# Rows of the normalised array at 4,160 bytes in place of 4,112, in a GNN layer with a mixture of experts

**Profiler page.** The page is one execution under the profiler, slowest core; times in us unless marked ns, Lnnn a source line. Parts: engine busy times, 40 slices in busy tenths (PEclk is TensorE's granted clock), DMA queues, the critical chain, the costliest instruction groups (busy, mean ns, idle before and its releaser), DMA issues.

```text
span 2689.9 us, 51044 instructions
## 1 busy us (share of the span) xinstructions
PE 2354.8 (88%) x14017; PEld 2071.3 (77%) x14018; DVE 1801.3 (67%) x5348; ACT 1101.6 (41%) x1696; POOL 1161.3 (43%) x1329
## 2 busy tenths in 40 slices
PE   3999999999999999367777777867669999999997
PEld 3888888888888888366666666766569999999996
DVE  8666666666666665266767776767647777777775
ACT  3222223222223222265656665656324444444443
POOL 5555555545555554223333323323324444444443
PEclk9999999999999999678889898889879999999998
DMA  5444445555555555578888888878644577677540
GB/s 186 128 133 133 137 136 143 149 144 151 152 150 149 150 149 134 138 246 180 207 180 185 206 197 180 196 183 192 167 77 82 122 158 161 145 163 149 106 76 5
DMA packets 182985, 405.19 MB, mean 151 GB/s; under 512 B 74410, under 2 KB 89454, under 8 KB 182634
## 3 DMA queue, kind: packets, MB, share of 16 engines
q0 software_dynamic: 83248, 206.89, 33.3%
q1 hardware_dynamic: 99706, 197.94, 28.3%
HBM read 249.76 MB, written 227.80 MB: 178 GB/s over the span
## 4 chain that ended last, share of the span: by engine, by line
PE 69%; DMA 12%; issue 9%; DVE 5%; POOL 3%; ACT 1%; POOLq 0%; SPq 0%; DVEq 0%; ACTq 0%
PE hp L1466 32%; PE pu L1624 10%; DMA acc_t<-acc,where_t 9%; PE agg L1484 5%; PE pu L1626 4%; PE tp L1612 3%; PE dp L1650 2%; PE tg L1651 2%; PE tg L1650 2%; PE dp L1651 2%; POOL listed L642 2%; PE dp L1566 1%; DVE x L1154 1%; PE tp L1530 1%; DMA listed<-tok,place_idx 1%
## 5 line engine op out<-in xcount | busy, mean ns | idle before, releaser
L1466 PE MATMUL hp<-w_hi,aggT_hi 128*128 128x512 f32 x1264 | 404.6, 401 | 0.0
L1624 PE MATMUL pu<-up_hl,x_hi 128*128 x1680 | 401.5, 336 | 0.6 <-DVE h_t L1412 0.6
L1466 PE MATMUL hp<-w_hi,aggT_lo 128*128 128x512 f32 x1264 | 397.4, 396 | 0.0
L1466 PE MATMUL hp<-w_lo,aggT_hi 128*128 128x512 f32 x1264 | 397.3, 396 | 0.0
L1626 PE MATMUL pu<-up_hl,x_lo 128*128 x1680 | 374.1, 223 | 0.0
L1626 PEld LDWEIGHTS pu<-up_hl,x_lo 128*128 128x128 f32 x1680 | 322.8, 192 | 0.0
L1624 PEld LDWEIGHTS pu<-up_hl,x_hi 128*128 128x128 f32 x1680 | 317.2, 189 | 1.1 <-issue 1.1
L602 POOL DMA_INDIRECT acc_t<-acc,where_t x79 | 88.7, 1123 | 476.1 <-DVE minus_mean L1163 378.2
L741 POOL DMA_INDIRECT out<-sum_t,put x105 | 168.1, 1601 | 281.7 <-DVE w_two L1389 198.8
L1466 PEld LDWEIGHTS hp<-w_lo,aggT_hi 128*128 128x128 f32 x1264 | 237.8, 188 | 57.7
L1466 PEld LDWEIGHTS hp<-w_hi,aggT_lo 128*128 128x128 f32 x1264 | 237.6, 188 | 57.3
(11 more groups left out here) (225 smaller groups left out, 5566.9 us busy)
## 6 DMA issues: line engine op xcount, KB each, us to landing
acc<-result SPq DMA_DIRECT2D x79, 520.0 KB, 5.1
x_in<-in_x SPq DMA_DIRECT2D x79, 512.0 KB, 3.5
normed<-xn SPq DMA_DIRECT2D x78, 512.0 KB, 3.2
out<-z_t SPq DMA_DIRECT2D x78, 512.0 KB, 6.0
up_raw<-in_up SPq DMA_DIRECT2D x38, 136.0 KB, 4.8
src_keys<-in_keys SPq DMA_DIRECT2D x79, 64.0 KB, 2.9
w_raw<-in_w SPq DMA_DIRECT2D x8, 512.0 KB, 9.8
second_d<-first SPq DMA_DIRECT2D x1, 4096.0 KB, 13.1
```

Of the source, the lines that this page charges most:

```text
L1466: mm = pe.matmul(out_ap[:, c0:c1], left, right[:, c0:c1], start=s, stop=e)
L1624: pe.matmul(to, x_hi[:, u, d, :], own, start=d == 0 and i == 0, stop=False, skip_group_check=True)
```

**Timings so far.**

| what | value |
|---|---|
| time, median of 3 (lowest to highest) | 2714.71 us (2711.35 to 2717.97) |
| profiled execution: its own time, its span | 2691.64 us, 2689.9 us |
| busy in the span: TensorE, VectorE, GpSimd, ScalarE | 88%, 67%, 43%, 41% |
| chain of waits: TensorE, DMA, issue, VectorE | 69%, 12%, 9%, 5% |
| in that chain, the gather `acc_t<-acc,where_t` | 9% |
| DMA: packets, bytes, under 512 B | 182985, 405.19 MB, 74410 |
| TensorE, busy tenths in 40 slices | `3999999999999999367777777867669999999997` |
| DMA, the same | `5444445555555555578888888878644577677540` |

**Reference program.**

```python
def gnn(x, W, a, src, dst):
    h = x @ W
    al, ar = h @ a[0, :d], h @ a[0, d:]
    e = exp(-leaky_relu(al[src] + ar[dst], 0.1))
    rowsum = segment_sum(e, src, N)
    h_prime = segment_sum(e[:, None] * h[dst], src, N)
    return elu(h_prime / (rowsum[:, None] + 1e-5))

def ffn(x, ...):
    scores = softmax(x @ gate_w + gate_b)
    weights, indices = top_k(scores, 2)
    routed_all = swiglu(x, rw1, rb1, rw2, rb2, rw3, rb3)          # 8 experts
    routed = sum(weights[..., None] * take_along_axis(routed_all, indices))
    shared = swiglu(x, sw1, sb1, sw2, sb2, sw3, sb3).mean(0)      # 2 experts
    return shared + routed

x = x + gnn(layernorm(x), W, a, src, dst)
x = x + ffn(layernorm(x), ...)
```

**Change tried.** A row of `normed` becomes 1,040 values (4,160 bytes, 65 times 64) in place of 1,028 (4,112 bytes). The tile `chosen` grows from 4 to 16 values a token, so that the store of the weights writes 64 bytes a row in place of 16; the twelve values more are zeros, cleared once by a new `memset` ahead of the routing stage. The buffer `rows_t` of the expert stage, its `memset` and the gather into it grow with the row. To make room, `ids` becomes a view of `in_class`, which is no longer used by then.

```diff
-XR = D + 4
+XR = D + 16
...
-                chosen = tile(route, "chosen", [P, GROUP, 4])
+                chosen = tile(route, "chosen", [P, GROUP, XR - D])
...
-                ids = tile(route, "ids", [P, P], i32)
+                ids = in_class[:, 0:2, :].rearrange("p i c -> p (i c)").bitcast(i32)
...
             dve.wait_ge(S["wmm_done"], CH)
+            order.done(dve.memset(chosen[:, :, :], 0.0))
             for i in range(4):
                 table_low(i)
```

**Predicted.** The prediction took TensorE to bound the expert stage and a chain of engines mostly the routing stage. A gain of at most 6 us, likelier 3, with clearing costing well under 1 us, gave 2712 us, range 2685 to 2726.

**Outcome.** The edit cost 1.9% of the run time.

| | before | after |
|---|---|---|
| time, median of 4 | 2713.03 us (2710.29 to 2717.97) | 2764.02 us (2761.77 to 2766.12) |
| ratio, 95% interval | | 1.0186 (1.0168 to 1.0204) |
| profiled execution: its own time, its span | 2691.64, 2689.9 us | 2763.95, 2762.2 us |
| mean time from one group's late gather (below) to the next group's | 40.06 us | 44.11 us |

The changed kernel is 1.9% slower.

The account below looks back on a forecast made before the run.

Parts of the forecast that it names:

- late gather: Routing stage: the gather of acc behind a group's four scatters into `listed`; VectorE waits for it 19 times, 97.3 us.
- VectorE's wait for the late gathers: Routing stage: 97.3 us over 19 waits ended by DMA, the only sizeable time a lighter store could give back.
- the change leaves them as they are: Routing stage: delays put down to the scatters of token numbers into `listed`, which the change was said not to alter.
- scatters "alone": End of the routing stage: two scatters alone, with little other traffic, were said to take 12.46 and 13.74 us.
- the aligned tile store: Store of each normalised tile: a tenth quicker, 0.3 of 3.2 us, shortening 19 or 20 late gathers; at most 6 us, likelier 3.
- the 64-byte weights: Routing-weight stores: four times the bytes might delay the next stores 0.5 us in each of 20 groups, about 2725 us.
- partly written blocks of `normed`: Routing stage: if these lengthen the scatters' delay, up to 97 us would go; chance one in six.

**Why the prediction was wrong.**

**The main cause.** The longer rows of `normed` pushed `listed`, which lies behind it in HBM, 479,232 bytes further on, and at that place the scatters of 4-byte token numbers hold up the DMA behind them longer. With the place alone changed, and rows and weights as before, the time rose by a ratio of 1.0181 (1.0161 to 1.0201); the change itself gave 1.0186 (1.0168 to 1.0204). With rows and weights changed and the place kept it was 0.9988 (0.9971 to 1.0006), and with only the arrays behind `listed` moved 0.9996 (0.9984 to 1.0009). The kernel with the place alone changed and the one with rows and weights alone changed were timed together: the gather of `acc` that follows a group's four scatters took 17.4 us in the first and 14.7 in the second, and the stretch from the first scatter to the last 788.7 us and 736.9. In the changed kernel itself that gather took 17.8 us, and VectorE waited 159.5 us for gathers where the profile of before has 14.1 and 97.3; that profile is of an execution quicker than the timed ones, so this difference is somewhat too large.

**Right: where time could be won or lost.** The prediction named VectorE's wait for the late gathers, 97.3 us, as the only sizeable time that a lighter store could give back, and put it down to the scatters into `listed`. With the scatters writing no list that wait was 2.5 us where it had been 159.5 in the changed kernel. As the most that could be won, 97 us was too low: the stretch from the first scatter to the last then took 600.5 us, 127.6 less than the 728.1 of before.

**Wrong: "the change leaves them as they are".** So the prediction put the delays by the scatters at nothing that the change could move. This step failed: at the new place of `listed` the scatters' delays grew and cost 1.8%. It followed from the diff, which has no line on the scatters, and treated an array's address as if it had no price. The allocation gives one array after another, so a longer row of one moves all that lie behind it. The forecast of 2712 us, with a range up to 2726, rests on that step; the time was 2764.02.

**Misread: scatters "alone".** The prediction took two waits at the stage's end, 12.46 and 13.74 us, for single scatters with little other traffic. Each is the wait for a whole group, four scatters and three, and a load of 4,096 KB was in flight during the second. With no list written that last wait was still 8.50 us, so not all of the 13.74 is the writes'. That the scatters' writes make the late gathers came out right all the same.

**Right in kind, too small to see: the aligned tile store.** It was taken to be a tenth quicker, worth about 3 us. With the rows and weights changed and the place kept the median store landed in 2.8 us in place of 3.2, somewhat more than the tenth. The time's interval then ran from 0.29% faster to 0.06% slower, which holds the 3 us (0.11%) and also nothing. The store does not stand on the chain of waits of the routing stage.

**Wrong reason for slower: the 64-byte weights.** The prediction's way to a slower kernel was that four times the bytes of weights would delay the stores behind. With the weights put back to 16 bytes a row, and the place as changed, the time stayed up at a ratio of 1.0184 (1.0164 to 1.0204), and their store landed in 2.9 us at 16 bytes there, 3.2 in the kernel before, and in 3.1 at 64.

**Wrong reason for faster: partly written blocks of `normed`.** One chance in six was given to the thought that these lengthen the scatters' delay, worth up to 97 us, which the range down to 2685 did not hold. With whole 64-byte writes and `listed` in its old place the time was 0.9988 (0.9971 to 1.0006) and VectorE's wait 106.9 us, not below the 97.3 of before. The Trainium skill, "DMA: Bandwidth & Descriptors", section "Specifications", puts the least transfer at full rate at 512 bytes, with a read-modify-write below it. Both 16 and 64 bytes a row lie below that, and the runs agree in so far as 64 gained nothing: the stores of the weights landed in 3.1 us, against 2.9 and 3.2 at 16.

**What is open.** Which property of an address makes it slow, and whether it is the place of `listed` itself or its distance from the other arrays that are read and written at the same time. With the classes' lists 41,472 bytes apart in place of 40,960 the changed kernel took 0.9927 (0.9902 to 0.9953) of the kernel before, and the gathers behind scatters 12.9 us each. So the addresses among the lists matter as well as the place of the whole. The Trainium skill, "DMA: Bandwidth & Descriptors", section "Latency and other measured facts", tells of copies whose rows lie 4 MiB apart in HBM: 103 GB/s, and full rate with 4 KiB added to the distance; it calls the reason, streams that fall on the same HBM channels, an inference. This case is like it only in that a distance between addresses changes the time; its distances are far smaller, its writes are of 4 bytes, and no run here shows that the reason is the same, or which lists collide.

**What to carry to other kernels.**

Before a change of an array's size in HBM, list which arrays move with it, and ask which of them take scattered small writes; to time the change itself, hold those in place with a spacer. When a comparison comes out against every term of the sum, time the places alone: here that explained all of it. And scattered 4-byte writes also hold up the transfers issued behind them: without them this routing stage ran 600.5 us between its first and last scatter in place of 728.1 in the kernel before, so their layout (81 rows a class gave 708.1, even at the slower place) is worth more than the alignment of the large stores beside them.

**What the runs showed of the hardware that was not expected.**

- A move of the scatters' target by 479,232 bytes changed the wait for the last three scatters, beside a load of 4,096 KB, from 13.74 us (15.14 at the old place in a run timed together with it) to 20.00, and the whole kernel by 1.8%.
- With 512 numbers of 4 bytes scattered ahead of it, 2 KB in all, a 520 KB gather took 11 to 20 us from its issue, before and after the change. With the same scatters and as many packets, but no writes into the lists, the same seventeen gathers landed in 3.8 to 4.4 us, and a load of 4,096 KB in 12.4 us in place of 27.3 to 34.7.
- The median store of a tile, 512 KB, landed in 3.2 and 3.3 us where its rows lay 4,112 bytes apart, and in 2.8 and 2.7 us where they lay 4,160 (65 times 64) apart, each over all 78 stores of a run.
